# Two cross-attention layers: tiles and scores interleaved lane by lane, values in pairs, compact denominators

**Profile.** One profiled execution on the slowest core, in us unless ns is written; L12 is line 12 of the kernel. 1 busy time (PEld: TensorE's weight loads), 2 busy tenths in 40 slices (PEclk: granted clock), 3 DMA queues, 4 the chain that ended last, 5 costly groups with the idle time before them and its releaser, 6 DMA issues.

```text
span 288.9 us, 6858 instructions; the slowest of 8 cores (278.4 to 288.9 us)
## 1 busy us (share of the span) xinstructions
PE 258.1 (89%) x2090; PEld 136.7 (47%) x2090; DVE 212.6 (74%) x408; ACT 171.5 (59%) x218; POOL 76.9 (27%) x78
## 2 busy tenths in 40 slices
PE   7769986989999999987999999897879999997983
PEld 8535664645454444533564444444433454543441
DVE  3764855377869989897859999896676799887134
ACT  2643214576775767485785775667714676577870
POOL 8360792044859930052010000141400000000000
PEclk9995976699999999999999999999955799999997
DMA  6791097000393700000030000000300000010001
GB/s 128 245 248 27 3 247 191 0 3 18 77 230 75 174 3 20 2 20 6 20 111 3 18 21 3 19 3 15 120 1 6 16 19 3 20 39 22 10 11 36
DMA packets 8993, 16.17 MB, mean 56 GB/s; under 512 B 1520, under 2 KB 5488, under 8 KB 8960
## 3 DMA queue, kind: packets, MB, share of 16 engines
q1 hardware_dynamic: 7892, 13.05, 17.6%
q0 software_dynamic: 624, 1.64, 1.8%
q10 hardware_dynamic: 444, 1.06, 1.1%
HBM read 4.79 MB, written 0.52 MB: 18 GB/s over the span
## 4 chain that ended last, share of the span: by engine, by line
PE 57%; DVE 15%; issue 12%; DMA 8%; ACT 4%; POOL 1%; DVEq 1%; ACTq 0%; POOLq 0%; SPq 0%
PE po L706 17%; PE ring L580 14%; PE ps L683 13%; DVE negmax L928 8%; PE ring L548 3%; DMA late<-w_qkv 3%; PE ring L557 3%; DMA q_stack<-nm_t 3%; PE ps L540 2%; DMA q_stack<-q_split 1%; PE ps L612 1%; PE ring L588 1%; PE ring L540 1%; DVE stats L893 1%; ACT probs L869 1%
## 5 line engine op out<-in xcount | busy, mean ns | idle before, releaser
L928 DVE TENSOR_REDUCE negmax<-ring 128x1 f32<-128x512 f32 x256 | 162.6, 681 | 43.2 <-PE ring L580 41.9
L869 ACT ACTIVATE probs<-ps 128x1024 f32<-128x1024 f32 x128 | 129.9, 1023 | 50.9 <-PE ps L683 49.9
L580 PE MATMUL ring<-k_stack,q_stack 64*128 64x512 f32 x256 | 80.6, 459 | 9.5 <-DVE negmax L928 4.8
L683 PE MATMUL ps<-q_stack,k_stack 64*128 64x256 f32 x512 | 67.4, 340 | 2.2 <-DMA q_stack<-nm_t 2.2
L683 PEld LDWEIGHTS ps<-q_stack,k_stack 64*128 64x128 f32 x512 | 41.3, 195 | 50.3 <-issue 49.7
L706 PE MATMUL po<-probs,vx 128*32 128x256 f32 x768 | 62.2, 396 | 0.6 <-ACT o_raw L835 0.2
L580 PEld LDWEIGHTS ring<-k_stack,q_stack 64*128 64x128 f32 x256 | 39.4, 200 | 27.8 <-issue 26.3
L706 PEld LDWEIGHTS po<-probs,vx 128*32 128x32 f32 x768 | 15.4, 108 | 24.7 <-issue 24.4
L706 PE MATMUL po<-probs,k_split 128*32 128x256 f32 x256 | 22.9, 436 | 1.0 <-ACT o_raw L835 1.0
L968 DVE RECIPROCAL dens<-dens 128x64 f32<-128x64 f32 (+1 forms) x32 | 16.1, 528 | 7.4 <-DMA dens<-o_raw 7.4
L1121 POOL TENSOR_TENSOR rstd<-var,mhalf 128x2 f32<-128x2 f32 x4 | 2.9, 714 | 66.2 <-DVE var L898 66.2
(11 more groups left out here) (116 smaller groups left out, 209.1 us busy)
## 6 DMA issues: line engine op xcount, KB each, us to landing
k_stack<-k_split SPq DMA_DIRECT2D x12, 256.0 KB, 4.9
k_stack<-k_split_next SPq DMA_DIRECT2D x9, 256.0 KB, 4.3
q_stack<-q_split SPq DMA_DIRECT2D x9, 128.0 KB, 2.9
dens<-o_raw SPq DMA_DIRECT2D x15, 64.0 KB, 1.9
attn<-o_raw SPq DMA_DIRECT2D x15, 64.0 KB, 2.0
q_stack<-q_split_next POOLq DMA_DIRECT2D x3, 256.0 KB, 6.7
q_stack<-q_split POOLq DMA_DIRECT2D x6, 128.0 KB, 2.7
probs<-ctxT SPq DMA_DIRECT2D x1, 512.0 KB, 6.6
```

What stands on the lines that cost most here:

```text
L580: mm = nc.tensor.matmul(dst, q_stack[lane, 2 * g + j, at:at + P], k_stack[l][lane, 2 * g + j, BANK * kh:BANK * kh + BANK], start=True, sto ...
L683: mm = nc.tensor.matmul(ps[:, s % 2, i, HQ * j:HQ * j + HQ], k_stack[l][lane, 2 * g + j, P * kb:P * kb + P], q_stack[lane, 2 * g + j, HQ * ...
L869: nc.scalar.activation(probs[:, s % PROBS, :], ps[:, s % 2].rearrange("p i n -> p (i n)"), ACT.Exp, scale=SCALE).then_inc(probs_ready, 1)
L928: nc.vector.tensor_reduce(negmax[:, G % 2, kh, col:col + 1], src, AX.X, ALU.max, negate=True).then_inc(vector_emptied, 1)
```

**Old kernel.**

| what | value |
|---|---|
| median of 3 runs | 292.86 us (291.59 to 293.56) |
| profiled execution: span of its slowest core (core 4) | 288.9 us |
| spans of the 8 cores in it | 278.4 to 288.9 us |
| TensorE busy (PE) | 258.1 us, 89% |
| VectorE busy (DVE) | 212.6 us, 74% |
| ScalarE busy (ACT) | 171.5 us, 59% |
| GpSimd busy (POOL) | 76.9 us, 27% |
| chain that ended last, by engine | PE 57%, DVE 15%, issue 12%, DMA 8%, ACT 4% |

**Task.**

```python
# layer 0
Q, K, V = query @ Wq.T + bq, key_value @ Wk.T + bk, key_value @ Wv.T + bv    # 16 heads of 16
attn = softmax(Q K^T / sqrt(16))
x = (attn V) @ W_o.T + b_o + query
x = (x - mu) / jnp.sqrt(var + LN_EPS) * ln_gamma + ln_beta
# layer 1
xn = layer_norm(x, ln_gamma, ln_beta)
q = xn @ bit_quant(Wq).T + bq
k = context @ bit_quant(Wk).T + bk
v = context @ bit_quant(Wv).T + bv
probs = softmax(q k^T * SCALE)
out = x + ((probs v) @ bit_quant(Wo).T + bo)
```

**Modification.**

- The items of each step are spelled out as letters in `PATTERN`: `t` a max tile, `b` and `a` the scores of lane 1 and lane 0, `p` the values of one step, the others are the side items. Before, a step was: all scores, two tiles, values of two steps back. Now it is tile, scores of lane 1, tile, scores of lane 0, and behind every second step the values of two steps. The probabilities have four buffers instead of three.
- Side items (V and K of layer 1, transposes, query projection) are cut into pieces of 256 columns, one ring bank each, at other steps. The steps 20 and 21 of the middle units, which had no tiles, have them.
- In six of eight chunks the denominators are laid out compactly (128 x 16) by the DMA, inverted in one operation, and spread over 128 x 256 by two DMAs of GpSimd. In the two chunks of `DIRECT` they are spread first and inverted in two pieces of 128 columns. The multiplications run on GpSimd instead of VectorE.
- The steps of copying, placing, inverting, and of the layer norm are other ones; at the start the sync queue waits for the first maxima to be placed before it stacks keys of groups 2 and 3.

```diff
-PROBS = 3
-PIECES = 4
+PROBS = 4
+DUP = DH
+QBLK = HQ // DUP
 
 
 FIRST_TILES = 24
+V0_AHEAD = 6
+TAIL_VALUES = 2
 MAX_LAG = 3
-V0_STEP = 2
-FIRST = 2
-
-
-TILES_OF = ("22222222222222222222222222222222",
-            "22222222222222222222004242222222",
-            "22222222222222222222004242222222",
-            "22222222222222222222200000000000")
+
+
+PATTERN = (
+    "tbtau tbta tbtau tbtapp tbta tbtappgm tbta tbtapp",
+    "tbta tbtapp tbtak tbtappk tbtak tbtappmk tbta tbtapp",
+    "tbta tbtappk tbtakh tbtappk tbtak tbtappm tbta tbtapp",
+    "tbta tbtapp tbta tbtapp tbta tbtappm tbta tbtapp",
+    "tbta tbtapp tbta tbtapp tbta tbtappmo tbtao tbtapp",
+    "tbta tbtapp tbta tbtapp tbta tbtappmxx tbta tbtappqq",
+    "tbta tbtapp tbta tbtappw tbtaw tbtappmw tbtaw tbtappw",
+    "tbtaw tbtappw tbtaw tbtapp tbta tbtappm tbta tbtapp",
+    "tbta tbtapp tbta tbtapp tbta tbtappmo tbtao tbtapp",
+    "tbta tbtapp tbta tbtapp tbta tbtappmxx tbta tbtappqq",
+    "tbta tbtapp tbta tbtapp tbtah tbtappm tbta tbtapp",
+    "tbta tbtapp tbta tbtapp tbta tbtappm tbta tbtapp",
+    "tbta tbtapp tbta tbtapp tbta tbtappm tbta tbtapp",
+    "tbta tbtapp tbtao tbtappo tbta tbtappm tbta tbtapp",
+    "tbta tbtapp tbta tbtapp ba bappm ba bapp",
+    "ba bapp ba bapp ba bapp ba bapp",
+)
 ABS_STEPS = (2, 3, 4, 5)
-GAM_STEP = 5
-K1_STEPS = (10, 11, 17, 18)
-V1_STEPS = (51, 51, 51, 53)
 QUANT_STEPS = (5, 13, 21, 29)
-BO_STEPS = (18, 84)
 RES_STEP = 18
 ADD_STEPS = (27, 29, 88, 91)
 
 
-INVERT_AFTER = {(0, 0): (4, 5, 6, 7), (0, 1): (4, 4, 5, 6),
-                (1, 0): (4, 4, 5, 5), (1, 1): (4, 4, 5, 6),
-                (2, 0): (4, 6, 6, 6), (2, 1): (3, 4, 5, 6),
-                (3, 0): (2, 3, 3, 5), (3, 1): (-5, -4, -4, -3)}
-DIVIDE_AFTER = {(0, 0): (5, 10), (0, 1): (5, 6),
-                (1, 0): (4, 10), (1, 1): (5, 6),
-                (2, 0): (6, 6), (2, 1): (6, 7),
-                (3, 0): (8, 9), (3, 1): (-4, -2)}
-
-
-O_AFTER = (7, 7, 8)
-STATS, STANDARD = (8, 13), (10, 14)
-TURN, SPLIT_X1, PROJECT_Q1, SPLIT_Q1, STACK_Q1 = 15, 16, 17, 18, 20
-PLACE_ATTN = 2
+COPY_O = 2
+PLACE_ATTN = 3
+DIRECT = ((0, 1), (1, 1))
+INVERT = 4
+SPREAD = 4
+DIVIDE = 7
+INVERT_DIRECT = (3, 4)
+DIVIDE_DIRECT = 4
+STATS, STANDARD = (7, 11), (8, 12)
+SPLIT_X1 = 14
+SPLIT_Q1 = 16
 PLACE_MAX = 2
-
-AFTER_TILES = {("k", 1, 0, 1), ("v", 0, 3), ("v", 1, 3), ("xnT", 0), ("o", 0, 1), ("o", 1, 0), ("o", 1, 1), ("o", 2, 1)}
...
+CHUNKS = [(u, c) for u in range(UNITS) for c in range(NC)]
+INVERTED = {chunk: sum(QB if x in DIRECT else 1 for x in CHUNKS[:n + 1]) for n, chunk in enumerate(CHUNKS)}
+SPREADS = {chunk: sum(x not in DIRECT for x in CHUNKS[:n + 1]) for n, chunk in enumerate(CHUNKS)}
...
+def chunk_step(u, c):
+
+    return KB * (NG * u + 2 * c + 2) - (KB if (u, c) == (UNITS - 1, NC - 1) else 0)
...
-    side = {s: [] for s in range(STEPS + 1)}
-    side[V0_STEP].append(("v", 0, 3))
-    side[GAM_STEP].append(("gam",))
-    for G in range(1, GROUPS):
-        side[KB * G - 3].append(("maxT", G))
-    for n, item in enumerate([("k", 1, c, kh) for c in range(NC) for kh in range(KH)]):
-        side[K1_STEPS[n]].append(item)
-
-    for n in range(KB // 2):
-        side[V1_STEPS[n]].append(("v", 1, n))
-    for l in range(NL):
-        side[BO_STEPS[l]].append(("bo", l))
-    for u in range(UNITS - 1):
-        end = KB * NG * (u + 1)
-        for qb in range(QB):
-            side[end + O_AFTER[u]].append(("o", u, qb))
-        if u < 2:
-            side[end + TURN].append(("xnT", u))
-            side[end + PROJECT_Q1].append(("q1", u))
-    side[STEPS] += [("dens",)] + [("o", UNITS - 1, qb) for qb in range(QB)]
-    plan = {-1: pro}
-    for s in range(STEPS + 1):
-
-        at = FIRST_TILES + sum(tiles_of(n) for n in range(s))
-        mine = tiles[at:at + tiles_of(s)]
-        late = [x for x in side[s] if x[0] == "maxT" or x in AFTER_TILES]
-        plan[s] = mine[:FIRST] + [x for x in side[s] if x not in late] + mine[FIRST:] + late
+    kinds = {"t": tiles[FIRST_TILES:],
+             "a": [("scores", s, 0) for s in range(STEPS)],
+             "b": [("scores", s, 1) for s in range(STEPS)],
+             "p": [("values", s) for s in range(STEPS)],
+             "u": [("v", 0, kb) for kb in range(V0_AHEAD, KB)],
+             "g": [("gam",)],
+             "m": [("maxT", G) for G in range(1, GROUPS)],
+             "k": [("k", 1, c, kh, piece) for c in range(NC) for kh in range(KH) for piece in range(2)],
+             "w": [("v", 1, kb) for kb in range(KB)],
+             "h": [("bo", l) for l in range(NL)],
+             "o": [("o", u, qb) for u in range(UNITS - 1) for qb in range(QB)],
+             "x": [("xnT", u, c) for u in range(2) for c in range(NC)],
+             "q": [("q1", u, c) for u in range(2) for c in range(NC)]}
+    taken = {kind: iter(items) for kind, items in kinds.items()}
+    plan = {s: [next(taken[kind]) for kind in pattern] for s, pattern in enumerate(" ".join(PATTERN).split())}
+    plan[-1] = pro
+    plan[STEPS] = [("dens",)] + [("o", UNITS - 1, qb) for qb in range(QB)]
     return plan
...
+        dens_part = sb("dens_part", [P, NC, QBLK])
+        strip = sb("strip", [P, NC, HQ])
+        dens_row, zeros = strip[0:2 * GH], strip[P // 2:P // 2 + 2 * LANES, 0, :]
+        nm_t = strip[P // 4:P // 4 + 2 * GH, :, :].bitcast(F32R)
...
-                for to, first, placed in ((dens, 1, dens_placed), (attn, 0, attn_placed)):
-                    sp.dma_start(to[row:row + GH * DH, g // 2, :], o_raw[first:P:2, G % 2, :]).then_inc(placed[G % 2], 16)
+                rows = slice(row, row + GH * DH)
+                if (unit_of(G), g // 2) in DIRECT:
+                    sp.dma_start(dens[rows, g // 2, :], o_raw[1:P:2, G % 2, :]).then_inc(dens_placed[G % 2], 16)
+                else:
+                    sp.dma_start(dens_part[rows, g // 2, :],
+                                 o_raw[1:P:VCOLS, G % 2, :].rearrange("h (b i) -> h b i", b=DUP)
+                                 ).then_inc(dens_placed[G % 2], 16)
...
             stack_q(sp, 0, 0)
             stack_k(0, 1)
+            sp.wait_ge(max_placed[0], 16)
             for g in range(2, NG):
                 stack_k(0, g)
...
+                lane = slice(LROWS * i, LROWS * i + LROWS)
                 for j in range(2):
-                    for i in range(LANES):
-                        lane = slice(LROWS * i, LROWS * i + LROWS)
-                        mm = nc.tensor.matmul(ps[:, s % 2, i, HQ * j:HQ * j + HQ],
-                                              k_stack[l][lane, 2 * g + j, P * kb:P * kb + P],
-                                              q_stack[lane, 2 * g + j, HQ * half:HQ * half + HQ],
-                                              start=True, stop=True)
+                    mm = nc.tensor.matmul(ps[:, s % 2, i, HQ * j:HQ * j + HQ],
+                                          k_stack[l][lane, 2 * g + j, P * kb:P * kb + P],
+                                          q_stack[lane, 2 * g + j, HQ * half:HQ * half + HQ],
+                                          start=True, stop=True)
                 mm.then_inc(scores_full, 1)
...
             for s in range(STEPS):
-                scores(s)
-                items = PLAN[s]
-                for item in items[:FIRST]:
-                    fill(item)
-                if s >= 2:
-                    values(s - 2)
-                for item in items[FIRST:]:
-                    fill(item)
+                for item in PLAN[s]:
+                    if item[0] == "scores":
+                        scores(item[1], item[2])
+                    elif item[0] == "values":
+                        values(item[1])
+                    else:
+                        fill(item)
 
             outs = [item for item in PLAN[STEPS] if item[0] == "o"]
             banks = [start_item(item) for item in outs]
             for bank, item in zip(banks, outs):
                 for c in range(NC - 1):
                     project_out(bank, item, c)
-            values(STEPS - 2)
-            values(STEPS - 1)
+            for s in range(STEPS - TAIL_VALUES, STEPS):
+                values(s)
             fill(("dens",))
 
...
-                act.wait_ge(scores_full, s + 1)
+                act.wait_ge(scores_full, LANES * (s + 1))
...
-                if s % KB == 1 and s > KB:
+                if s % KB == COPY_O and s > KB:
...
+            def invert_direct(u, c, qb):
+
+                rows = placed_rows(dve, dens_placed, u, c)
+                d = dens[rows, c, P * qb:P * qb + P]
                 nc.vector.reciprocal(d, d).then_inc(dens_inverted, 1)
 
-            def chunk_end(u, c):
-                return KB * (NG * u + 2 * c + 2)
-
-            def divide(u, c, qb):
-
-                rows = placed_rows(attn_placed, u, c)
-                dve.wait_ge(dens_inverted, PIECES * (NC * u + c) + PIECES // QB * (qb + 1))
-                qs = slice(P * qb, P * qb + P)
```

(138 more changed lines are left out.)

177 lines of the change are left out of this document (88 added, 89 removed).

**Predicted.** In the 128 steps VectorE (94% busy in 170 to 180 us) was taken to bind, TensorE's floor only a little lower. Terms -7, -1.5, -2, -1, +3, +1 sum to -7.5 us: 285.5 us, range 277 to 296.

**Outcome.** The edit cost 3.2% of the run time.

The changed kernel is slower. Its median is 301.12 us (299.52 to 301.85, 4 runs), that of the kernel before 292.23 us in the same series; the ratio is 1.0319, 95% interval 1.0267 to 1.0371. I had predicted 285.5 us, with a range to 296.

A forecast was written before the change was run, and what follows sets the result against it.

The forecast's parts named there:

- The late reciprocals and copies are a small matter: VectorE's DMA waits before reciprocals shrink, -1.5 us; group-opening values come late after their scores, 0.2 us at 15 groups, +3.
- VectorE's waits before reciprocals shrink: The 7.4 us VectorE stood for a DMA before reciprocals shrink with the later place; TensorE had filled banks, so -1.5.
- the wait for the copy: Values that open a group come about one exponential and one copy after the scores ahead: 0.2 us at 15 groups, +3.
- Compact reciprocals take 11 us off VectorE: Reciprocals on VectorE fall from 16.1 us to about 5; some 6 in 10 of the 11 lie in full stretches: -7.
- a step of 1.41 us: A steady step without side work, 166.51 to 167.92, in which VectorE needs two row maxima, 1.27 to 1.36 us.
- Values of two steps together save a switch: One switch of tile shape saved per two steps, but VectorE binds there: -1 us.
- The start gains 2 us: First max rows no longer queue behind stacking: -2 of the 2.2 us wait before the scores.
- The wait for the stacked queries stays, with its half clock: The 4.16 us of DMA on the chain stays, and so does clock 0.50 behind it in 210 to 220 us.
- The other side: First-half hole, TensorE stands some 3 us, second stretch at clock 0.50 costs 5 to 8 more: about 296; slower overall 0.18.

**Why the prediction was wrong.**

The forecast was 285.5 us, a gain of 7.5; measured were 301.12 us against 292.23, a loss of 3.2%.

**The main cause of the outcome: the finished group is copied out of PSUM one exponential later.** With that one constant put back (copy behind the second exponential of the next group, everything else of the change kept) the kernel took 292.35 us, 1.0058 of the time before instead of 1.0319. So 2.6 of the 3.2% hang on it, 7.6 us. It works in two ways, which the trace shows and which were not run apart. TensorE waits 5.4 us in 11 places for the copy before it may begin the next group's values (1.2 us in 3 places before the change). And the denominators land later than VectorE's reciprocal stands in the program: at step 67 VectorE waited 2.72 us with full tiles before it, TensorE 3.01 us, and the clock was 0.75 in the 10 us from 190. That stop is 3.0 to 3.7 us on four cores, where the DMA took 3.5 to 4.1 us until the reciprocal could start, and 1.5 to 1.6 us on the four where it took 2.0. These waits and this stop are gone with the early copy (one at step 20 stays).

This explains most of the loss. It does not explain why the forecast gain stayed away: even with the early copy the kernel was no faster than before. The best one measured took 287.89 us against 290.53, a gain of 2.6 us and not 7.5; it had the early copy, the first chunk's reciprocal three steps later, the values of one step behind every step, and the multiplication of two chunks back on VectorE.

Point by point, each step of the prediction:

- *The late reciprocals and copies are a small matter: VectorE's waits before reciprocals shrink, -1.5 us; the wait for the copy costs 0.2 us at 15 groups, +3 us.* This is the step that failed. The wait for the copy was mis-sized only a little, 5.4 less 1.2 is 4.2 us. The first half had the wrong sign. VectorE's waits for denominators grew from 7.4 to 17.6 us (13.6 and 4.0). 10.1 of them came at once near the end, where no tiles are left, and held up no tile (6.4 of the 7.4 before were of that kind too). But three shorter ones held up the ring: TensorE stood 3.5 us at step 20, 1.5 us at step 35 and 3.0 us at step 67, with half clock after the first (0.53 in 90 to 100 us on the slowest core). I looked only at where the reciprocals went and not at what had to come before them, a copy that moved back by one exponential, and a sync queue with six stacking DMAs and a load ahead. One stop of this kind did go with the change: before, on six of eight cores, though not on the slowest, VectorE stood 2.1 to 2.9 us for denominators at about step 116 and TensorE 2.3 to 3.1 us behind it, and steps 112 to 119 fell from 14.0 to 11.4 us.
- *Compact reciprocals take 11 us off VectorE, 7 of them on the path.* The first number was right: 16.1 us before, 3.8 for the four of 128x128 and 1.5 for the six compact ones after. The second failed. With pairs the bound is the trip through three banks, not VectorE's load: two undisturbed steps take 3.0 us against 2.63 to 2.77 before, although the matmuls in them are the same. And without pairs they took 2.64 us, so where TensorE does not wait there was next to nothing to win. The forecast had worked from a step of 1.41 us, which is the longer one of two (1.41 and 1.25).
- *Values of two steps together save a switch, -1 us.* They save 0.14 us per two steps (1.00 us for 16 matmuls against twice 0.57), and the order by lanes loses it: tiles and scores of a step take 0.75 us (163.96 to 164.71) against 0.67 before (165.77 to 166.44). On the other side stand TensorE's waits before tiles, 20 to 23 us instead of 5 to 6; without the long stops 16 to 17 us were left of them. With early copy and the first chunk's reciprocal three steps later, values of one step behind every step brought the kernel from 1.0019 to 0.9929 of the time before, 2.6 us (1.6 us by the medians): pairing costs, it does not save.
- *The start gains 2 us.* It did: the wait of the first scores (2.2 us on the slowest core) is gone on every core, and the first exponential starts at 44.3 us instead of 46.3, median of the eight cores.
- *The wait for the stacked queries stays, with its half clock.* It did not: the new plan issues these DMAs three steps earlier, and TensorE's list of waits no longer has them (1.8 us before, on the slowest core). In their place the scores of step 87 wait 1.6 us for the row of maxima, but the clock is 1.00 from 200 to 240 us, and the 0.50 that stood in 210 to 220 us is gone. Low clock moved to other places; the medians of the two dies are 0.946 and 0.956 after, 0.964 and 0.946 before, so it is not what makes the difference of the whole.
- *The other side: a hole after the query projection, 296 us.* The side was right, the mechanism was another: stops of 3.5 and 3.0 us did come, but before reciprocals. So its direction came true for another reason than the one given.

What the rest of the loss is made of is only in part settled. Putting the first chunk's reciprocal three steps later took steps 16 to 23 from 22.5 to 15.8 us and gave 1% or less (1.0222 against 1.0319, the intervals overlap); with the early copy too the kernel was at 1.0019. The time turned up again in steps 32 to 39, 20.7 us instead of 15.9, where the multiplication that the change had moved to GpSimd stood behind 11 us of quantising and adding, and TensorE waited 4.9 us in two places. With that multiplication back on VectorE these steps took 17.0 us, yet the timed runs gave 1.0005, which the intervals don't tell from 1.0019. Whether the lane order alone, the fourth probability buffer or the compact denominators alone help or harm was not tried.

**What to carry to other kernels.**

When an operation is moved in an in-order engine's program, follow its inputs back through every queue (copy, sync queue, DMA) and place it by when they land, in steps of the new schedule; a blocked small operation costs the time of everything behind it, here 1.5 to 3.7 us of TensorE for a reciprocal of under 1 us. Look at how many tiles come in a row when the ring has fewer banks: here, with three banks, two steps with four tiles in a row took 3.0 us and with two and two 2.64 us. And work taken to an idle engine is only free where that engine is idle at that moment: GpSimd is busy 30% of the span, and for 11 us just where its result was needed.

**What the runs showed that I had not expected.**

- A reciprocal of 128x16 takes 246 ns, of 128x64 541 ns, of 128x128 948 ns: 6.3 ns for each further element of a row (702 ns over 112), against about 1.2 ns in the row maximum (635 ns for 512, its fixed part included).
- The way by compact denominators is long: the gathering DMA of 8 KB landed after a median of 2.0 us and the spreading one of 128 KB after 4.2 us, one behind the other, against 1.9 us for a direct placement of 64 KB. It takes 1.5 us of VectorE for six chunks, but seems to suit only a product that is wanted much later.
- One hole hid another: taking 6.7 us out of one group of steps (first chunk's reciprocal three steps later, copy still late) put 3.5 us into another, where TensorE waited 1.4 to 2.9 us for a backlog of GpSimd.
